# Other banks for projection 3, and another order of the fp32r products, scores and transposes on TensorE

**Profile.** The page is one execution under the profiler, slowest core; times in us unless marked ns, Lnnn a source line. Parts: engine busy times, 40 slices in busy tenths (PEclk is TensorE's granted clock), DMA queues, the critical chain, the costliest instruction groups (busy, mean ns, idle before and its releaser), DMA issues.

```text
span 154.4 us, 2064 instructions; the slowest of 8 cores (152.9 to 154.4 us)
## 1 busy us (share of the span) xinstructions
PE 147.2 (95%) x762; PEld 91.9 (60%) x762; DVE 117.4 (76%) x223; ACT 64.2 (42%) x107; POOL 12.7 (8%) x12
## 2 busy tenths in 40 slices
PE   6989999999999999999999999599999999999990
PEld 3356455666567585745844854385496585784730
DVE  1086669999999999999686689907999949688211
ACT  3186774699969555107628405003203223002000
POOL 2000011000000000000610060050014000000000
PEclk9999999999999999999999999999999999999997
DMA  6999999999876999899988290470064280210303
GB/s 133 239 313 311 317 363 341 348 324 336 306 235 195 260 295 323 198 94 322 334 238 285 79 216 4 105 167 0 0 160 117 58 216 0 97 44 0 136 0 136
DMA packets 16346, 29.49 MB, mean 191 GB/s; under 512 B 1224, under 2 KB 9552, under 8 KB 16336
## 3 DMA queue, kind: packets, MB, share of 16 engines
q1 hardware_dynamic: 16336, 29.36, 64.9%
HBM read 25.16 MB, written 4.20 MB: 190 GB/s over the span
## 4 chain that ended last, share of the span: by engine, by line
PE 91%; DMA 4%; DVE 1%; ACT 0%; SPq 0%; issue 0%
PE ps L882 29%; PE ps L950 28%; PE ps L1007 10%; PE ps L1011 9%; PE ps L986 5%; DMA slot<-xa 4%; PE ps L937 3%; PE ps L994 2%; PE ps L927 2%; PE ps L940 1%; DVE x_ph L654 1%; PE ps L1071 1%; DVE xb L696 0%; ACT x_hi L413 0%; DVE xb L658 0%; PE ps L1085 0%
## 5 line engine op out<-in xcount | busy, mean ns | idle before, releaser
L950 PE MATMUL ps<-b_hi,hg_lo 128*128 128x512 bf16 x64 | 24.7, 386 | 0.0
L950 PE MATMUL ps<-b_lo,hg_hi 128*128 128x512 bf16 x64 | 24.1, 377 | 0.0
L882 PE MATMUL ps<-a_hi,x_lo 128*128 128x512 bf16 x64 | 20.6, 388 | 0.0
L882 PE MATMUL ps<-a_lo,x_hi 128*128 128x512 bf16 x64 | 19.9, 378 | 0.0
L882 PE MATMUL ps<-a_hi,x_hi 128*128 128x512 f32 x64 | 17.9, 418 | 0.4 <-ACT x_hi L413 0.4
L950 PE MATMUL ps<-b_hi,hg_hi 128*128 128x512 f32 x64 | 15.9, 401 | 1.6 <-DVE xb L658 1.6
L390 POOL TENSOR_TENSOR xb<-xb,bias_bc 128x1024 f32<-128x1024 f32 x4 | 10.4, 2604 | 83.2 <-DVE xb L658 83.2
L680 DVE TENSOR_TENSOR z<-ps,ctx_bc 128x512 f32<-128x512 f32 x8 | 9.2, 1147 | 9.2 <-PE ps L994 9.2
L1007 PE MATMUL ps<-q_hi,z_hi 128*128 128x512 f32 x64 | 15.8, 399 | 0.0
L1011 PE MATMUL ps<-q_hi,z_lo 128*128 128x512 bf16 x64 | 15.1, 388 | 0.0
L950 PEld LDWEIGHTS ps<-b_hi,hg_hi 128*128 128x128 f32 x64 | 11.9, 188 | 4.9 <-DVE xb L658 2.1
(11 more groups left out here) (129 smaller groups left out, 235.3 us busy)
## 6 DMA issues: line engine op xcount, KB each, us to landing
raw<-q SPq DMA_DIRECT2D x8, 512.0 KB, 9.4
slot<-xa SPq DMA_DIRECT2D x7, 512.0 KB, 9.9
slot<-an SPq DMA_DIRECT2D x4, 512.0 KB, 16.5
slot<-b SPq DMA_DIRECT2D x4, 512.0 KB, 17.9
raw<-an SPq DMA_DIRECT2D x4, 512.0 KB, 11.1
raw<-b SPq DMA_DIRECT2D x4, 512.0 KB, 5.5
xb<-x SPq DMA_DIRECT2D x4, 512.0 KB, 8.0
x_phases<-x_ph SPq DMA_DIRECT2D x4, 512.0 KB, 4.9
```

The lines of the kernel that those rows point to most:

```text
L882: return pe.matmul(ps[:, bank, :], w, v, start=(first and part == 0), stop=(final and part == 2))
L950: return pe.matmul(ps[:, X1[t][h], :], w, v, start=(part == 0 and c == 0), stop=(part == 2 and c == JC - 1))
```

**Starting point.**

| | before |
|---|---|
| median of 3 runs | 157.72 us (157.38 to 158.22) |
| the profiled execution's own time | 156.15 us |
| its span on the slowest core (core 6) | 154.4 us (cores: 152.9 to 154.4) |
| TensorE busy | 147.2 us, 95% of the span |
| VectorE / ScalarE busy | 117.4 us (76%) / 64.2 us (42%) |
| mean granted TensorE clock | 0.995 to 1.000 by core |
| TensorE in the chain that ended last | 91% |

**Reference program.**

```python
def _L0_cond_ref(x, embedding, W0, b0, W1, b1, W2, b2, weight, bias_k):
    h = jax.nn.gelu(embedding @ W0 + b0, approximate=False)
    h = jax.nn.gelu(h @ W1 + b1, approximate=False)
    att = jax.nn.softmax((h @ W2 + b2) / T, axis=-1)
    agg_w = jnp.einsum('bk,koi->boi', att, weight[..., 0])
    agg_b = att @ bias_k
    return jnp.einsum('boi,bih->boh', agg_w, x) + agg_b[:, :, None]

def _L0_ffn_ref(x, A, B, Wr):                      # A (64, 16, 1024), B (64, 1024, 16), Wr (64, 1024)
    scores = xf @ Wr.T
    top_vals, top_idx = jax.lax.top_k(scores, TOPK)            # 16 of 64
    G = zeros.at[rows, top_idx].set(softmax(top_vals))
    h = jnp.einsum('nd,krd->nkr', xf, A)
    return jnp.einsum('nkr,kdr->nd', h * G[:, :, None], B) * SCALING

def _L1_cond_ref(x, c, weight, c_weight, bias):    # 9 taps, 4 groups, along the 1024 positions
    out = lax.conv_general_dilated(x, weight, ..., padding=[(4, 4)], feature_group_count=4)
    return out + (c @ c_weight.T)[:, :, None] + bias[None, :, None]

def _L1_ffn_ref(x, qw, sw, bias):
    return x @ (qw * sw).T + bias

x = x + _L0_ffn_ref(_L0_cond_ref(x, ...), ...)     # x (64, 64, 1024)
x = x + _L1_ffn_ref(_L1_cond_ref(x, ...), ...)
```

**Patch.** Projection 3 goes to banks 0 and 1 in place of 2 and 3; its leads wait for h_sum 8, and the first quantized product waits for the read-out of projection 3. The fp32r products of chunks 4 to 7 of the first half stand together, followed by all scores, and then by the bf16 products of these four chunks. The leads of quarter 0 come ahead of the transposes of sc_t and of the products for agg_b. On ScalarE the copy of sc_t stands ahead of a_lead(4), and a_lead(7) ahead of row_sum(2).

```diff
--- before.py
+++ after.py
@@ -200,8 +200,8 @@
         P1 = (6, 7, 0, 4)
         SC, RSW, G_T = 0, T * KX, 1
         MIX = ((2, 3, 4, 5), (6, 7, 0, 1), (6, 7, 0, 1), (6, 7, 0, 1))
-        X1 = ((2, 3), (4, 5), (2, 3), (2, 3))
-        X1_USER = (None, None, 0, 2)
+        X1 = ((2, 3), (4, 5), (2, 3), (0, 1))
+        X1_USER = (None, None, 0, None)
         Z = (4, 6)
         Y = (0, 1)
         YCUT = [((0, HALF), (HALF, HALF))] * T
@@ -495,17 +495,17 @@
             act.activation(bias_hi[:, :, :], bias_terms[:, :, :], ACT.Copy).then_inc(bias_hi_sb, 1)
             agg_lead(0)
             a_lead(3)
+            act.wait_ge(sc_t_ps, 1)
+            act.activation(sc_t[:, :], ps[:, SC_T, :], ACT.Copy).then_inc(sc_t_sb, 1)
             a_lead(4)
             row_sum(0)
             agg_lead(1)
             a_lead(5)
             row_sum(1)
-            act.wait_ge(sc_t_ps, 1)
-            act.activation(sc_t[:, :], ps[:, SC_T, :], ACT.Copy).then_inc(sc_t_sb, 1)
             a_lead(6)
             agg_lead(2)
+            a_lead(7)
             row_sum(2)
-            a_lead(7)
             p_lead(0, 0)
             p_lead(0, 1)
             agg_lead(3)
@@ -905,6 +905,25 @@
                     if c < LC - 1 and part == 2:
                         last.then_inc(step_ps, 1)
 
+            def step_lead(c):
+
+                pe.wait_ge(x_hi_sb, c + 1)
+                pe.wait_ge(a0_hi_sb, c)
+                for t in range(T):
+                    hidden_part(P0[t], c, t, 0, False, False)
+
+            def step_rest(c):
+
+                pe.wait_ge(x_lo_sb, c + 1)
+                pe.wait_ge(a0_lo_sb, c + 1)
+                for part in (1, 2):
+                    for t in range(T):
+                        last = hidden_part(P0[t], c, t, part, False, c == LC - 1)
+                        if c == LC - 1 and part == 2:
+                            last.then_inc(p_ps, 1)
+                if c < LC - 1:
+                    last.then_inc(step_ps, 1)
+
             def quarter_leads(t):
 
                 for c in range(LC):
@@ -952,7 +971,7 @@
             def project_leads(t):
 
                 for h in range(2):
-                    if t >= 2:
+                    if X1_USER[t] is not None:
                         pe.wait_ge(x1_sb, 2 * X1_USER[t] + h + 1)
                     for c in range(JC):
                         if h == 0 and c % KH == 0:
@@ -1001,6 +1020,8 @@
                     hs = slice(h * HALF, (h + 1) * HALF)
                     if t >= 1:
                         pe.wait_ge(y_sb, 2 * (t - 1) + h + 1)
+                    else:
+                        pe.wait_ge(x1_sb, 2 * (T - 1) + h + 1)
                     for c in range(LC):
                         if h == 0 and c % (LC // 2) == 0:
                             pe.wait_ge(z_hi_sb, 2 * t + c // (LC // 2) + 1)
@@ -1033,16 +1054,16 @@
             pe.wait_ge(l_of_sb, 1)
             pe.matmul(ps[:, SMALL, ATT:ATT + T * NK], rowvec_sb[:, SEL:SEL + P], l_of[:, :, :].rearrange("p t k -> p (t k)"),
                       start=True, stop=True).then_inc(att_ps, 1)
-            steps(range(4, 6))
+            for c in range(4, LC):
+                step_lead(c)
             pe.wait_ge(wr_lo_sb, 1)
-            for c in range(4):
-                scores_t(c)
-            step(6)
-            for c in range(4, LC):
+            for c in range(LC):
                 pe.wait_ge(x_lo_sb, c + 1)
                 scores_t(c)
-            step(7)
-
+            for c in range(4, LC):
+                step_rest(c)
+
+            quarter_leads(0)
             pe.wait_ge(consts, 1)
             pe.wait_ge(sc_t_sb, 1)
             for t in range(T):
@@ -1054,7 +1075,6 @@
             pe.wait_ge(bias_lo_sb, 1)
             pe.matmul(ps[:, AGG_B, :], ones_r[:, :], bias_lo[:, :, :].rearrange("p t n -> p (t n)"),
                       start=False, stop=True).then_inc(agg_b_ps, 1)
-            quarter_leads(0)
             quarter_rests(0)
 
             pe.wait_ge(agg_b_sb, 1)
@@ -1105,9 +1125,9 @@
             mixed(3)
             project_rests(2)
 
+            pe.wait_ge(h_sum, 8)
             project_leads(3)
             pe.wait_ge(taps_lo_sb, 1)
-            pe.wait_ge(h_sum, 8)
             pe.wait_ge(x1_sb, 4)
             convolve(0)
             project_rests(3)
```

**Effect.** Faster: a run takes 1.5% less time than it did.

| | before | after |
|---|---|---|
| median | 157.89 us (157.38 to 158.22, 4 runs) | 155.19 us (154.99 to 155.87, 4 runs) |
| ratio | | 0.985, 95% interval 0.9809 to 0.9892 |
| the profiled execution's own time | 156.15 us | 154.99 us |
| its span on the slowest core | 154.4 us | 153.2 us (core 5) |
| mean granted TensorE clock | 0.995 to 1.000 | 0.998 to 1.000 |

The two profiled executions, both at the full clock, are only 1.2 us apart. Set beside the kernel before again at another time, with the full clock in both, the changed kernel took 154.6 to 155.0 us against 156.2 to 156.5 us: ratio 0.9902, interval 0.9874 to 0.9931.

What follows compares the result with a forecast made beforehand. The prediction took TensorE, busy for 95% of the span at full clock where the change acts, to bound the kernel. Its terms, -1.6 - 0.05 + 0.2, gave about -1.45 us, or 156.3 us, between 155.5 and 157.2.

Steps and rivals of the forecast that it cites:

- The wait of 1.6 us ahead of projection 3 vanishes whole: Ahead of projection 3: TensorE's idle stretch for VectorE's read-out of projection 2 from banks 2 and 3 should vanish: -1.6 us.
- The new waits, of the leads and of the first quantized product, cost nothing: Ahead of quantized products: waiting for projection 3's read-out costs nothing; leads' wait for block 3's gated sum, needed anyway, likewise.
- Putting products of one type together is worth under 0.1 us: TensorE's first-half products: each spared change between fp32r and bf16 saves some 0.02 us, in all under 0.1 us.
- ScalarE's new order, with the row sum of chunk 2 behind the copy a_lead(7), costs 0.2 us: Row sums and b_hi(1) come about 1 us later; VectorE passes about 0.5 us to gated_sum(0) before quarter 3: +0.2 us.
- The sum: Whole kernel: -1.6 - 0.05 + 0.2, about -1.45 us.
- The forecast time: Whole kernel: 156.3 us, between 155.5 and 157.2; faster by over 0.5% given a chance of 0.82.

**Why the direction was right and the gain larger than forecast.**

**Main cause.** The kernel is faster because projection 3 no longer waits for the read-out of projection 2. The time from the last mixing of block 3 to the first convolution fell from 13.40 to 11.49 us, with the banks changed alone as well as in the whole change, and the rest of the kernel behind it kept its length to 0.01 us. The kernel with this part alone took 158.61 us against 160.46 us, 1.85 us less, with the clock lowered early in both.

**The wait of 1.6 us ahead of projection 3 vanishes whole.** Right, and it was worth 1.9 us. The 1.6 us were the idle time between the modelled end of one product and the start of the next. Start to start the cost is larger: the 16 fp32r products (leads) behind the wait took 3.94 us; in the changed kernel they ran through with the 32 bf16 products (rests) ahead of them in 10.68 us on most cores, of which the 32 rests alone are 7.05 us, which leaves 3.63 us for the 16 leads. The term was mis-sized by 0.3 us. How much of that is lost on the engine, and how much is the modelled end, is not shown.

**The new waits, of the leads and of the first quantized product, cost nothing.** Right. The read-out of projection 3 ended at 113.49 us and the first quantized product began at 113.64 us without a pause; the last stretch, from the first convolution to the last product, is 48.3 us on every core that had the full clock there.

**Putting products of one type together is worth under 0.1 us.** Nearly: the stretch in question, from the products for att to the transposes of the gates, is 0.13 us shorter, and with the transposes of the scores put back in their old place it was 34.52 us again, as before (34.50 us). So this comes from the transposes' place, and none of it from putting the fp32r products of the last four chunks together.

**ScalarE's new order, with the row sum of chunk 2 behind the copy a_lead(7), costs 0.2 us.** The links were the ones forecast, the size was wrong. ScalarE stood 0.93 us for TensorE ahead of a_lead(7), which the row sum had filled before, b_hi(1) came late, VectorE stood 0.58 us for it, the sum of block 0 came late, and TensorE stood 0.47 us. The stretch from the transposes of the gates to projection 0 grew from 7.09 to 7.85 us, and less the 0.13 us that TensorE came early, 0.63 us were lost. With row_sum(2) put back ahead of a_lead(7) the stretch was 7.09 us on all cores and both waits were gone. The forecast had set the end of the sum (54.65 us) against the step of the chain at 55.06 us; but TensorE had started its leads at 54.82 us, so that there were 0.17 us of slack and not 0.4. And VectorE passed on 0.70 us, where the forecast had 0.5: counted from the start of TensorE's products for att, which come ahead of all this, its sum ended at 34.68 us before and at 35.38 us after.

**The sum.** -0.13 - 1.91 + 0.76 = -1.3 us at the full clock, where 1.45 us were forecast; that the two are so near is luck, as the errors of the terms (-0.3, -0.1 and +0.55 us) nearly cancelled. By these stretches the banks alone would gain 1.9 us, and the new order of products and copies gives 0.6 us of it back: timed alone at the full clock, it made the kernel slower (ratio 1.0025, 1.0005 to 1.0045). Timed at the full clock, the change gave ratios of 0.9902 (0.9874 to 0.9931) and 0.9922 (0.9890 to 0.9954), 1.2 to 1.5 us.

**The forecast time.** 156.3 us was too high, and its range from 155.5 us just missed the median of 155.19 us, because the sum was taken from a median of 157.72 us. Of 19 later runs of the kernel before, with mean clocks of 0.985 or more on every core, 17 took 156.0 to 156.5 us, as its profiled execution did (156.15 us); the other two took 157.0 and 157.2 us, the first of them with 0.995 or more on every core. The runs of 157.4 to 158.2 us were 1.6 us above that. That they had a lowered clock in the first third is the likeliest reading, and an inference, as those runs left no record of their clock: on another occasion, with 0.81 granted on stretches between 15 and 52 us, the same kernel took 160.4 us, and the 4 us lay ahead of the gates. The four runs of the change had mean clocks of 0.996 or more on every core. So about half of the measured 2.7 us is work, and that is shown; that the other half comes from the clock of the runs of before is likely, and not shown.

**What stays open.** Whether the new order of products and copies itself spares clock. Alone, it was faster than before (0.9938) when the chip lowered the clock, and slower (1.0025) at the full clock, and its slowest cores had mean clocks of mostly 0.97 to 0.98 where the kernel before had 0.96. Yet the variant with row_sum(2) put back, which gives TensorE the same order of products, had 0.96 on a core in 5 of its 6 runs. Chance and an effect of the order are not told apart.

**What to carry to other kernels.**

Price a wait of the bounding engine by the starts of its operations on both sides, and not by the idle time of the profile: a stop of 1.6 us cost 1.9 us. Where another engine is busy without a pause, read the slack to its consumer from the consumer's first start in the timeline; a reordering that delays one copy by 1 us then shows which wait it will make. Work that is ready belongs in front of an operation that must wait: here a row sum of 1 us filled ScalarE's wait of 0.93 us, and put behind that wait it delayed the copies that followed. Before a forecast is taken from a median, compare the profiled execution's own time with it: a profiled execution 1% shorter than the median is a sign that the timed runs contain something that the profile does not show.
